# Feed-forward heads between the query pairs, and evictions between the query-weight sums, in an attention and feed-forward layer

### What is the reference?

```python
xn = _layernorm(x, axis=-1)                       # x: [2, 4096, 4096] float32
q = jnp.einsum('bse,edh->bsdh', xn, Wq) + bq      # 32 heads of 128
k = jnp.einsum('bse,edh->bsdh', xn, Wk) + bk      # 8 heads, each repeated 4 times
v = jnp.einsum('bse,edh->bsdh', xn, Wv) + bv
k = jnp.repeat(k, SCALE, axis=-1)
v = jnp.repeat(v, SCALE, axis=-1)
scores = jnp.einsum('bsdh,bseh->bsde', q, k) / np.float32(np.sqrt(D))
attn = jax.nn.softmax(scores, axis=-1)            # per token, 128 x 128
out = jnp.einsum('bsde,bseh->bsdh', attn, v)
y = jnp.einsum('bsd,od->bso', xn, weight) + bias
lo = jnp.einsum('bsr,bor->bso', jnp.einsum('bsd,brd->bsr', xn, A), Bw) * LORA_SCALE
return x + out.reshape(x.shape) + y + jnp.where(use_lora, lo, 0)
```

### What does the change do?

Ten feed-forward units instead of six come ahead of the attention steps: four before query pair 2, six between pairs 2 and 3. Their stores and reloads go through ScalarE's queue instead of SyncE's. VectorE's evictions of query pairs and units stand singly between weight sums, each after a stated sum. The adapter products move behind the third value head, into banks 4 and 5, and their loads behind the third value head's weights on GpSimd's queue. The second key weights 4 and 5 wait for token tiles 6 and 7 instead of 4 and 5. In the attention steps `k_block` and one `m_block` move one step later.

```diff
--- before.py
+++ after.py
@@ -21,7 +21,7 @@
 NB = 64
 LAG = 9
 STEPS = NB + LAG + 1
-NPRE = 3
+NPRE = 5
 G0, G1, G2 = 44, 12, 8
 NBUF = 4
 VB = (0, 6)
@@ -256,8 +256,6 @@
                 sy.dma_start(out=kp2[hh % 2][:].rearrange("p (i d) -> p i d", i=4),
                              in_=scr_k[rows].rearrange("(i a) j d -> (a j) i d", i=4)).then_inc(s_k2[hh % 2], 16)
 
-            for u in range(2 * NPRE):
-                unit_turn(u)
             s_side(0)
             s_side(1)
             st_side(0)
@@ -279,17 +277,12 @@
             g.dma_start(out=ident[:], in_=id_d).then_inc(s_id, 16)
             for s in range(4):
                 g.dma_start(out=ring[s][:], in_=wall[s]).then_inc(s_w[s], 16)
-            g.wait_ge(s_xl[1], 32)
-            g.wait_ge(s_xr[1], 32)
+            g.wait_ge(s_xl[0], 48)
+            g.wait_ge(s_xr[0], 48)
             g.dma_start(out=ring[4][:], in_=wall[4]).then_inc(s_w[4], 16)
-            g.wait_ge(s_xl[2], 32)
-            g.wait_ge(s_xr[2], 32)
-            g.dma_start(out=ring[5][:], in_=wall[5]).then_inc(s_w[5], 16)
             g.wait_ge(s_xl[1], 48)
             g.wait_ge(s_xr[1], 48)
-            g.dma_start(out=aall[:], in_=ah_d).then_inc(s_ab, 16)
-            g.dma_start(out=brow[0:64, :], in_=bh_d).then_inc(s_ab, 16)
-            g.dma_start(out=brow[64:128, :], in_=bh_d).then_inc(s_ab, 16)
+            g.dma_start(out=ring[5][:], in_=wall[5]).then_inc(s_w[5], 16)
             for s in range(2, 4):
                 g.wait_ge(s_tr, 32)
                 g.dma_start(out=ring[4 + s][:], in_=wall[4 + s]).then_inc(s_w[4 + s], 16)
@@ -300,6 +293,10 @@
                 else:
                     g.wait_ge(s_v, 2 * (j - 2))
                 g.dma_start(out=ring[j % 3][:], in_=wall[8 + j]).then_inc(s_w[j % 3], 16)
+                if j == 2:
+                    g.dma_start(out=aall[:], in_=ah_d).then_inc(s_ab, 16)
+                    g.dma_start(out=brow[0:64, :], in_=bh_d).then_inc(s_ab, 16)
+                    g.dma_start(out=brow[64:128, :], in_=bh_d).then_inc(s_ab, 16)
 
             def add_attention(group, lo, hi):
 
@@ -396,17 +393,18 @@
                     elif tt == NT - 1:
                         mm.then_inc(s_pw, 1)
 
-
-            t.wait_ge(s_ab, 48)
-            for c in range(CH):
-                lo = 64 * (c % 2)
-                for half in range(2):
-                    if c == 0:
-                        t.wait_ge(s_kqev, 11 + half)
-                    mm = t.matmul(bank(2 + half)[lo:lo + 64, :], aall[:, c * 64:(c + 1) * 64],
-                                  xnT[:, c * TPC + half * 512:c * TPC + (half + 1) * 512],
-                                  start=(c < 2), stop=(c >= 30))
-            mm.then_inc(s_xa, 1)
+            def adapters():
+
+                t.wait_ge(s_ab, 48)
+                for c in range(CH):
+                    lo = 64 * (c % 2)
+                    for half in range(2):
+                        if c == 0:
+                            t.wait_ge(s_kqev, 13 + half)
+                        mm = t.matmul(bank(4 + half)[lo:lo + 64, :], aall[:, c * 64:(c + 1) * 64],
+                                      xnT[:, c * TPC + half * 512:c * TPC + (half + 1) * 512],
+                                      start=(c < 2), stop=(c >= 30))
+                mm.then_inc(s_xa, 1)
 
             def value_head(j):
                 t.wait_ge(s_w[j % 3], 16 * (2 + j // 3))
@@ -446,9 +444,9 @@
 
                 for pr in range(4):
                     if sb == 0 and pr < 2:
-                        t.wait_ge(s_xaev, pr + 1)
+                        t.wait_ge(s_kqev, 11 + pr)
                     elif sb == 0:
-                        t.wait_ge(s_kqev, 11 + pr)
+                        t.wait_ge(s_xaev, pr - 1)
                     else:
                         t.wait_ge(s_kqev, 16 + 4 * (sb - 1) + pr + 1)
                     for side in range(2):
@@ -463,18 +461,23 @@
                                           start=(c == 0), stop=(c == CH - 1))
                     mm.then_inc(s_kq, 1)
 
+            def early_units(lo, hi):
+                for u in range(lo, hi):
+                    for i in range(33):
+                        ff_matmul(u, i)
+
             for j in range(3):
                 value_head(j)
+            adapters()
             query_pair(0)
             value_head(3)
             value_head(4)
             query_pair(1)
             for j in range(5, 8):
                 value_head(j)
+            early_units(0, 4)
             query_pair(2)
-            for u in range(2 * NPRE):
-                for i in range(33):
-                    ff_matmul(u, i)
+            early_units(4, 2 * NPRE)
             query_pair(3)
 
 
@@ -632,7 +635,23 @@
                 kq_store(e)
             for j in range(5, 8):
                 value_evac(j)
-            for e in range(24, 32):
+
+            def early_turn(u):
+
+                a.wait_ge(s_fev, u + 1)
+                a.dma_start(out=out_d[u], in_=jb[u % NBUF][:]).then_inc(s_js[u % NBUF], 16)
+                w = u + NBUF - 1
+                if w >= NBUF:
+                    a.wait_ge(s_js[w % NBUF], 16 * (w // NBUF))
+                    a.dma_start(out=jb[w % NBUF][:], in_=xr_d[w]).then_inc(s_jl[w % NBUF], 16)
+
+            for u in range(4):
+                early_turn(u)
+            for e in range(24, 28):
+                kq_store(e)
+            for u in range(4, 2 * NPRE):
+                early_turn(u)
+            for e in range(28, 32):
                 kq_store(e)
 
             for b in range(NB):
@@ -737,7 +756,7 @@
                 v.wait_ge(s_sel, 4)
                 v.wait_ge(s_xa, 1)
                 for half in range(2):
-                    v.tensor_scalar(xaT[:, half * 512:(half + 1) * 512], bank(2 + half), hm[:, 0:1], None,
+                    v.tensor_scalar(xaT[:, half * 512:(half + 1) * 512], bank(4 + half), hm[:, 0:1], None,
                                     ALU.mult).then_inc(s_xaev, 1)
 
             def unit(u):
@@ -754,32 +773,33 @@
                                     att[:, j * TPC + half * 512:j * TPC + (half + 1) * 512],
                                     ALU.add).then_inc(s_add, 1)
 
+
             q_weights(0, 6)
             for e in range(8, 12):
                 kq_evac(e)
             q_weights(6, 8)
             for e in range(12, 16):
                 kq_evac(e)
-            q_weights(8, 10)
+            q_weights(8, 20)
             xa_evac()
-            q_weights(10, 21)
-            for e in range(16, 20):
+            at = 20
+            for e, to in ((16, 22), (17, 24), (18, 25), (19, 27), (20, 35), (21, 37), (22, 39), (23, 40)):
+                q_weights(at, to)
+                at = to
                 kq_evac(e)
-            q_weights(21, 34)
-            for e in range(20, 24):
+            for u, to in enumerate((48, 50, 51, 53)):
+                q_weights(at, to)
+                at = to
+                unit(u)
+            for e, to in ((24, 54), (25, 56), (26, 57), (27, 58)):
+                q_weights(at, to)
+                at = to
                 kq_evac(e)
-            q_weights(34, 50)
-            for e in range(24, 28):
-                kq_evac(e)
-            q_weights(50, 56)
-            unit(0)
-            unit(1)
-            q_weights(56, 60)
-            unit(2)
-            unit(3)
-            unit(4)
-            unit(5)
-            q_weights(60, 64)
+            for u in range(4, 2 * NPRE):
+                if at < 64:
+                    q_weights(at, at + 2)
+                    at += 2
+                unit(u)
             for e in range(28, 32):
                 kq_evac(e)
 
@@ -831,11 +851,11 @@
                         m_block(2 * tile)
                 for u in mine:
                     unit(u)
-                if n % 8 == 2 and 1 <= n // 8 <= 8:
+                if n % 8 == 3 and 1 <= n // 8 <= 8:
                     m_block(2 * (n // 8) - 1)
                 if n % 4 == 0 and n >= 8 and (n - 8) // 4 < 16:
                     q_block((n - 8) // 4)
-                if n % 4 == 1 and n // 4 + 1 < 16:
+                if n % 4 == 2 and n // 4 + 1 < 16:
                     k_block(n // 4 + 1)
                 b = n - LAG - 1
                 if 0 <= b < NB:
```

### What does the profiler show before the change?

One profiled execution on the slowest core, in us unless ns is written; L12 is line 12 of the kernel. 1 busy time (PEld: TensorE's weight loads), 2 busy tenths in 40 slices (PEclk: granted clock), 3 DMA queues, 4 the chain that ended last, 5 costly groups with the idle time before them and its releaser, 6 DMA issues.

```text
span 1081.0 us, 15795 instructions; the slowest of 8 cores (1053.9 to 1081.0 us)
## 1 busy us (share of the span) xinstructions
PE 934.6 (86%) x6181; PEld 469.1 (43%) x6280; DVE 508.4 (47%) x690; ACT 212.4 (20%) x137; POOL 50.7 (5%) x74
## 2 busy tenths in 40 slices
PE   1779799958939966984899999999999799999998
PEld 1345444427518435632754444444434343444443
DVE  4346322424431523431236777777677577632122
ACT  2536200220110220000000223233232232332000
POOL 1000100000000000000000000000001000101130
PEclk9699899988979987987899999999999899999999
DMA  9989999999695898498126665645658975787988
GB/s 252 231 230 186 174 224 219 261 257 330 179 268 165 216 259 278 129 261 227 45 47 159 145 139 109 145 118 117 139 127 151 191 143 131 138 175 141 185 161 156
DMA packets 88760, 194.85 MB, mean 180 GB/s; under 512 B 40816, under 2 KB 53360, under 8 KB 72176
## 3 DMA queue, kind: packets, MB, share of 16 engines
q0 software_dynamic: 16096, 62.69, 35.8%
q1 hardware_dynamic: 62016, 116.41, 35.1%
q10 hardware_dynamic: 10576, 14.75, 5.6%
HBM read 214.03 MB, written 31.72 MB: 227 GB/s over the span
## 4 chain that ended last, share of the span: by engine, by line
PE 56%; DMA 31%; DVE 6%; issue 5%; ACT 1%; SPq 0%; DVEq 0%; ACTq 0%
PE pb L436 34%; DMA stage<-wq 19%; DMA xt<-x_in 8%; PE sc L460 5%; PE pb L460 5%; PE pb L543 3%; PE sc L528 2%; PE sc L506 2%; DMA out<-jb 2%; DVE mbuf L826 1%; DMA kpl<-scr_k 1%; DVE w L726 1%; PE sc L532 1%; DVE bst L676 1%; PE pb L442 1%
## 5 line engine op out<-in xcount | busy, mean ns | idle before, releaser
L436 PE MATMUL pb<-xnT,w 128*128 128x512 bf16 x1975 | 469.9, 382 | 10.4 <-DVE jb L747 6.3
L436 PEld LDWEIGHTS pb<-xnT,w 128*128 128x128 bf16 x2048 | 191.6, 98 | 236.7 <-issue 27.9
L644 ACT ACTIVATE ex<-sc 128x2048 bf16<-128x2048 f32 x64 | 120.1, 1877 | 471.3 <-PE sc L532 467.5
L826 DVE TENSOR_REDUCE mbuf<-sc 128x16 bf16<-128x2048 f32 x64 | 146.5, 2289 | 80.4 <-PE sc L506 80.2
L714 DVE TENSOR_TENSOR stage<-stage 128x1024 f32<-128x1024 f32 x64 | 77.7, 1223 | 149.2 <-DMA stage<-wq 149.2
L460 PE MATMUL sc<-w,xnT 128*128 128x256 bf16 x512 | 65.5, 295 | 73.3 <-DVE w L726 73.3
L747 DVE SCALAR_TENSOR_TENSOR jb<-pb,fb_sb,jb 128x512 f32<-128x512 f32 x64 | 47.5, 744 | 102.6 <-PE pb L442 69.4
L460 PEld LDWEIGHTS sc<-w,xnT 128*128 128x128 bf16 x512 | 53.8, 106 | 85.2 <-issue 74.4
L363 PE MATMUL pb<-w,xnT 128*128 128x512 bf16 x248 | 60.3, 404 | 8.5 <-DMA w<-wall 4.3
L460 PE MATMUL pb<-w,xnT 128*128 128x256 bf16 x512 | 56.5, 273 | 0.0
L676 DVE BATCH_NORM_STATS2 bst<-xt 128x6 f32<-128x512 f32 x64 | 38.9, 678 | 36.1 <-DMA xt<-x_in 36.1
(11 more groups left out here) (62 smaller groups left out, 563.2 us busy)
## 6 DMA issues: line engine op xcount, KB each, us to landing
stage<-wq SPq DMA_DIRECT2D x64, 1024.0 KB, 12.8
w<-wall POOLq DMA_DIRECT2D x48, 1024.0 KB, 11.8
out<-jb SPq DMA_DIRECT2D x64, 256.0 KB, 6.2
jb<-xr SPq DMA_DIRECT2D x60, 256.0 KB, 6.0
xt<-x_in ACTq DMA_DIRECT2D x8, 1024.0 KB, 28.5
xt<-x_in SPq DMA_DIRECT2D x8, 1024.0 KB, 19.4
out<-att POOLq DMA_DIRECT2D x12, 512.0 KB, 15.2
out<-att POOLq DMA_DIRECT2D x4, 1024.0 KB, 18.3
```

What stands on the lines that cost most here:

```text
L436: t.matmul(bank(6 + half), ring[slot][:, i * P:(i + 1) * P], xnT[:, i * TPC + half * 512:i * TPC + (half + 1) * 512], start=(i == 0), stop ...
L644: a.activation(ex[b % 2][:], sc[:], AF.Exp, scale=QSCALE).then_inc(s_exp, 1)
L826: v.reduce_max(mbuf[tile % 2][:].rearrange("p (g i u) -> p i g u", g=4, i=8)[:, n % 8], sc[:].rearrange("p (g u e) -> p g u e", g=4, u=4), ...
```

### How fast was the old version?

| | us |
|---|---|
| time, median of 3 runs | 1074.82 (1072.23 to 1076.76) |
| the profiled execution, its own time | 1082.52 |
| its span on the slowest core | 1081.0 |
| TensorE busy (matmuls) | 934.6 (86%) |
| VectorE busy | 508.4 (47%) |
| ScalarE busy | 212.4 (20%) |
| chain that ended last: TensorE, DMA, VectorE, issue | 56%, 31%, 6%, 5% |

### Faster or slower?

New time over old: 0.9409, so faster.

| | before | after |
|---|---|---|
| time, median of 4 runs, us | 1074.58 (1072.23 to 1076.76) | 1010.00 (1008.62 to 1015.33) |
| ratio, 95% interval | | 0.9409 (0.9369 to 0.9448) |
| span of the profiled execution, slowest core, us | 1081.0 | 1008.7 |
| mean span of the 8 cores, us | 1066.7 | 1005.5 |
| TensorE busy (matmuls) | 934.6 us (86%) | 932.6 us (92%) |

The change made the kernel 64.6 us faster, 2 us beyond the fast end of the predicted range. TensorE's busy time hardly moved; the time came out of its waits. All rows of after are of core 1, one of the two slowest; its line 458 is line 460 of before, and 745 is 726.

A forecast was written before the change was run, and what follows sets the result against it. Between 247.7 and 517.3 us the kernel was taken as bound by delivery of query weights. The terms 45 + 2 - 4 = 43 us gave 1032 us, 8 times in 10 between 1012 and 1055 us.

The forecast's parts named there:

- The slower end that the prediction named: DMA engines can't be filled further, tail becomes bound by its 71 us of transfers: about 1082 us; chance of slower 0.05.
- the loop of query-weight loads: Between 247.7 and 517.3 us: VectorE's sum frees a stage, next 1 MB load starts; TensorE's four waits make 73.3 us.
- the share of the waits that comes back: Three stretches behind the first wait: 55 us of waits, 55 us of DMA slack, about 45 us counted on.
- The first pair's wait: First query pair: about a quarter of the waits (18 us) should stay, as DMA engines are full (1.00) before it.
- later loads of the second key weights: Up to the first pair: later second-key weights free the token loads a little, 2 us at most.
- The tail: From 1000 us on: 71 us of DMA work beside 76 us of TensorE, 28 us of the latter leave; costs 4 us.
- The stores off SyncE's queue: Takes stores and reloads off the queue where VectorE waits 19.79 us for a residual tile behind all query weights.
- the place of the units: 28 us of feed-forward work put ahead of the third query pair; it comes out of the tail and adds none.

### Why was the prediction right in its mechanism and wrong in its size?

The kernel became 64.6 us faster (ratio 0.9409, interval 0.9369 to 0.9448); 43 us was forecast, and 1010.0 us lies just below the range that began at 1012 us. The slower end that the prediction named, DMA engines that can't be filled further, did not come: they filled to a share of 1.01.

**The main cause was named rightly.** It is the loop of query-weight loads: a sum on VectorE frees a stage, the next 1 MB load starts. VectorE used to stop summing while it waited for a pair's four evictions: in 14.3 us of such waiting in the second pair the DMA engines were busy for 0.07 of the time, and 1.00 in the same pair after the change. With the evictions spread singly between sums, and nothing else changed, the kernel before became 3.8% faster (ratio 0.9624, interval 0.9568 to 0.9680), about 40 of the 64.6 us; with the spreading alone undone, the ratio went from 0.9409 to 0.9713. TensorE's wait in the second pair went with it: 18.56 us before, 1.82 us after (9.79 us in a second profile of the changed kernel), 18.81 us with the evictions in blocks again; averages over the eight cores are 18.1, 2.3 (4.1) and 18.3 us.

**The term that failed is the share of the waits that comes back.** The prediction counted 55 us of waits on weight sums in the second to fourth pairs and 55 us of slack in the DMA engines, and took 45 us, since two more heads' weights had to come through. TensorE's measured waits in these pairs went from 18.56 + 19.95 + 18.99 = 57.5 us to 1.8 us. The DMA engines had shares of 1.01, 1.01 and 0.95 there for 0.86, 0.80 and 0.74 before. Their busy time in those stretches rose from 214 to 225 us, but TensorE had more work there too, four units or 28.5 us, so the extra weights delayed nothing.

**Two gains were left out of that term.** The units ahead of the last pair waited 2.18 + 4.17 = 6.4 us on evictions that VectorE put off behind weight sums, which waited for loads (8.90 us before the longer of the two); these waits are gone. And TensorE ran slowly behind each wait: the 112 matmuls from 517.34 us on took 14.53 us to the next group, as many after the change, from 310.08 us on, took 12.23 us. Summed over the three pairs (2.3, 2.1 and 1.6 us) and the two units (1.7 us each) this is 9.3 us. So the term is 55.7 + 6.4 + 9.3 = 71 us on the slowest cores, not 45.

**The first pair came no earlier, and the later adapters were a loss.** The first pair's wait was to stay, and later loads of the second key weights were to gain 2 us. The wait went from 15.85 to 9.64 us, but a new one came up ahead of it, and the rest of the first pair started at 247.7 us before and at 250.4 us after: -2.7 us where +2 us was forecast (on average over the cores 240.4 and 248.1 us, -7.7 us). With the adapters gone from ahead of the value heads, the second value head comes to banks that VectorE has not emptied, because key stores have yet to land; TensorE waited there for 5.1 us in the profile of the result and 18.4 us in another run of the same kernel. Undoing the later adapters and key loads together took the ratio from 0.9428 (0.9390 to 0.9467) to 0.9374 (0.9336 to 0.9411), some 5 us; the intervals overlap a little, the times do not.

**The tail cost what was forecast, and the attention steps paid for it.** From the last feed-forward matmul to the end 4 us passed before and 8 us after, in a tail whose DMA share rose from 0.88 to 1.02: 4 us, as forecast, though the forecast took that figure without working it out, and over the eight cores it is 4.2 and 6.6 us, so the match is in part luck. Yet from the fourth pair's end to the kernel's end the time went from 534.9 to 503.9 us, which is 2.5 us more than the 28.5 us of the four units that moved. TensorE's waits on the row maxima in the attention steps, for which the prediction had no term, fell from 9.1 to 3.1 us. The five other runs that have `k_block` and one `m_block` one step later show 3.0 to 3.8 us, the one with the old places 7.8 us; this part was not tried by itself.

The profiled cores then add up: 71.4 - 2.7 + 2.5 = 71.2 us, against 72.3 us between the two spans. The profiled execution of before (1082.52 us) was slower than the timed ones. Averaged over the eight cores, the stretch from the first pair to the end of the fourth shrank by 38.5 us with 28.5 us more work in it, 67.0 us in all; the first pair starts 7.7 us later, and the part behind the fourth pair gains 1.9 us beyond the moved units: 67.0 - 7.7 + 1.9 = 61.2 us, the fall of the mean span, near the 64.6 us of the time.

**The stores off SyncE's queue were a second cause.** With them alone put back on that queue, the ratio was 0.9532 (0.9470 to 0.9594), about 12 us above the whole change, and VectorE waited 22.32 us for a residual whose reload stood behind the query weights. **For their rival, the place of the units, no effect was seen:** with all ten behind the third pair, that pair waited only 2.37 us and the ratio, 0.9452 (0.9376 to 0.9527), is not apart. The parts need not add up: with the spreading alone the fourth pair still waited 20.69 us, behind a wait of VectorE of 26.65 us for a residual. What six units instead of ten, or the units' evictions in groups, would give was left open.

### What carries over to other kernels?

Where a consumer's step also starts the next load, a wait put between two such steps can empty the DMA queue, as here (share 0.07) where little else was being loaded; spread other waiting work one piece at a time between the steps, each piece where it is already due. When the DMA share of a stretch is below one and the loop that holds it down is being removed, do not cut the wait down on a guess: here it came back in full, and with it what the engine had lost to a slow clock behind each wait. Before filler work is moved out of a place, look for what it covered: here the adapters had hidden part of the landing of key stores.

### What did the runs show of the hardware?

TensorE's clock falls in the waits and comes back only some time into the work. Windows of the kernel before, around the wait ahead of the rest of pair 3 (columns as in the windows above):

```profile
498.40:500.00 1.60, 0.00 (x0) 0.00 (x0) 0.00 (x0) 0.00 (x0) 0.00 (x0) 1.00 0.56 180
...
512.00:517.30 5.30, 0.00 (x0) 0.00 (x0) 5.19 (x7) 0.00 (x0) 0.00 (x0) 0.50 0.36 138
517.30:519.00 1.70, 1.66 (x9) 1.17 (x10) 0.00 (x0) 0.00 (x0) 0.00 (x0) 0.50 0.00 0
519.00:522.00 3.00, 3.00 (x16) 2.07 (x15) 0.00 (x0) 0.00 (x0) 0.00 (x0) 0.50 0.00 0
522.00:531.00 9.00, 9.00 (x84) 8.06 (x83) 0.69 (x1) 0.00 (x0) 0.00 (x0) 0.99 0.23 56
```

At the start of the wait the granted clock was 1.00 (2.4 GHz). At its end, and for the 25 matmuls recorded up to 522.0 us, it was 0.50 (1.2 GHz), and 0.99 behind them. The Trainium skill, "TensorE: Matmul & The Clock Gate", section "Part 1: The HAM clock gate (the "warmup" mystery)", says that a default state of 1.2 GHz follows idle time; the trace agrees.

With the loop unbroken one core's DMA engines moved 312 GB/s for 59.7 us (share 1.01), beside seven others at the same work. This figure counts the weights on GpSimd's queue as they are written, in bf16, not as they are read, in float32: the page shows 1024 KB for a load whose source is 128 x 4096 float32. The Trainium skill, "DMA: Bandwidth & Descriptors", section "Specifications", gives about 358 GB/s as the HBM limit of one core. The trace doesn't speak against it, nor show it as a limit: in this stretch GpSimd's queue is counted with 1.05 MB, and with as much again for float32 the rate is about 330 GB/s, an estimate; in single fortieths of the stretch the count itself reaches 395 GB/s. The row of that queue (MB, share of the engines' time):

```profile
q0 software_dynamic: 144, 1.05, 11.1%
```
